# Queries of an edge-attention kernel spread to the edges from three bf16 parts a node, stacked in the contraction

### What is the reference?

```python
q = (x @ Wq + bq).reshape(N, H, D)
k = (x @ Wk + bk).reshape(N, H, D)
v = (x @ Wv + bv).reshape(N, H, D)
e = (edge_attr @ We).reshape(-1, H, D)
k_e = k[src] + e
v_e = v[src] + e
alpha = einsum('ehd,ehd->eh', q[dst], k_e) / sqrt(D)
a = exp(alpha - segment_max(alpha, dst)[dst])
attn = a / segment_sum(a, dst)[dst]
out = segment_sum(attn[:, :, None] * v_e, dst)
# gate with x @ Wskip + bskip, layer norm, relu, residual, layer norm
```

### What does the change do?

The query table holds three bf16 rows a node: the query rounded to bf16, the rest rounded to bf16, and the rest of that. Beside the rows of the table stage and of the 44 later units, ScalarE rounds twice and VectorE subtracts twice for them. Each step of 1,024 edges is cut in four quarters of 256 edges; each has its own range of 42 nodes, beginning at the node of its first edge, so 126 rows of bf16, one load each. The one-hot matrix nodes x edges becomes bf16 with the node's one in three partitions (the distance is scaled by three, and the partition's number is rounded down to a multiple of three), and one matmul a tile, bf16 on bf16 with a contraction of 126, gives the f32 sum of the three parts in PSUM. The relative node numbers are counted from the quarter's first node, and the test that decides between the fast path and the general one now asks that every quarter spans fewer than 42 nodes. Loads of windows go from one or two a step (252 in all) to four a step (784 in all).

```diff
-EDGE_ROWS = 9
+EDGE_ROWS = 13
+QUARTERS = 4
+QUARTER = 256
+Q_NODES = 42
+Q_ROWS = 126
...
-        q_tab = nc.dram_tensor("q_tab", (ROWS, C), F32).ap()
+        q_tab = nc.dram_tensor("q_tab", (ROWS, QC), BF16).ap()
+        q_parts = q_tab.rearrange("n (k c) -> (n k) c", c=C)
...
-        q_win = sb("q_win", [P, 4, C])
-        hot_ne = sb("hot_ne", [P, 4, EDGES_G])
+        q_win = sb("q_win", [P, 2 * QUARTERS, C], BF16)
+        hot_ne = sb("hot_ne", [P, 4, EDGES_G], BF16)
+        q_made = sb("q_made", [P, 4, 2, Q_PARTS, C], BF16)
...
-            return 16 * sum(parts(p) for p in range(q % 2, q + 1, 2))
+            return 16 * QUARTERS * (q // 2 + 1)
...
-                if r < Q_ROUNDS:
-                    sp.dma_start(ahead_rows[:, r:r + 1, :], q_ahead[:, r, :, :].rearrange("p b c -> p (b c)").unsqueeze(1)
-                                 ).then_inc(ahead_st, 16)
+                if r == 11:
+                    sp.wait_ge(qleft_ok, 3)
+                    for k in range(Q_ROUNDS):
+                        sp.dma_start(ahead_rows[:, k:k + 1, :],
+                                     ahead3[:, k, :, :, :].rearrange("p b a c -> p (b a c)").unsqueeze(1)
+                                     ).then_inc(ahead_st, 16)
...
-                sp.wait_ge(qrow_ev, r - Q_AHEAD + 1)
-                sp.dma_start(q_rows(r), q_made[:, r % 4, 0:q_blocks(r), :]).then_inc(qrow_st[r % 4], 16)
+                sp.wait_ge(qleft_ok, 2 * (r - Q_AHEAD) + 5)
+                n = q_blocks(r)
+                sp.dma_start(q_rows(r), q_made[:, r % 4, 0:n, :, :].rearrange("p b a c -> p b (a c)")
+                             ).then_inc(qrow_st[r % 4], 16)
...
             def load_queries(q):
+                firsts_of = [sp.value_load(dst_all[0:1, q * TILES_Q + 2 * k:q * TILES_Q + 2 * k + 1], min_val=0, max_val=N_NODES)
+                             for k in range(QUARTERS)]
                 for u in range(parts(q)):
-                    nodes[2 * q + u] = window(2 * q + u)
+                    nodes[2 * q + u] = firsts_of[2 * u]
                 if q >= 2:
                     sp.wait_ge(q_ok, 2 * q - 2)
-                for u in range(parts(q)):
-                    sp.dma_start(q_win[:, 2 * (q % 2) + u, :], q_tab[bass.ds(nodes[2 * q + u], P), :]
+                for k in range(QUARTERS):
+                    sp.dma_start(q_win[0:Q_ROWS, QUARTERS * (q % 2) + k, :], q_parts[bass.ds(firsts_of[k] * Q_PARTS, Q_ROWS), :]
                                  ).then_inc(qw_ld[q % 2], 16)
...
-                    if q - 4 in build:
-                        store_queries(build[q - 4])
...
                         store_first(q - 4)
+                    if q - 4 in build:
+                        store_queries(build[q - 4])
...
                 for t in range(TILES_G):
-                    mm = pe.matmul(q_ps[u][:, t * P:(t + 1) * P], hot_ne[:, 2 * par + u, t * P:(t + 1) * P],
-                                   q_win[:, 2 * par + min(u, parts(q) - 1), :], start=True, stop=True)
+                    mm = pe.matmul(q_ps[u][:, t * P:(t + 1) * P], hot_ne[0:Q_ROWS, 2 * par + u, t * P:(t + 1) * P],
+                                   q_win[0:Q_ROWS, QUARTERS * par + 2 * u + t // 2, :], start=True, stop=True)
...
-                               bias=neg_id[:, :]).then_inc(disten_ok, 1)
+                               bias=neg_id[:, :], scale=float(Q_PARTS)).then_inc(disten_ok, 1)
...
             def queries_out(r):
-                act.wait_ge(qrow_mm, r - Q_AHEAD + 1)
-                if r >= Q_AHEAD + 4:
+                k = r - Q_AHEAD
+                act.wait_ge(qrow_mm, k + 1)
+                if k >= 2:
+                    act.wait_ge(qleft_ok, 2 * k + 1)
+                n = q_blocks(r)
+                act.copy(q_full[:, r % 2, 0:n, :], xr_to[:, 0:n, 0:C]).then_inc(qrow_ev, 1)
+
+            def query_high(r):
+                k = r - Q_AHEAD
+                act.wait_ge(qrow_ev, k + 1)
+                if k >= 4:
                     act.wait_ge(qrow_st[r % 4], 16 * len(range(r - 4, Q_AHEAD - 1, -4)))
                 n = q_blocks(r)
-                act.copy(q_made[:, r % 4, 0:n, :], xr_to[:, 0:n, 0:C]).then_inc(qrow_ev, 1)
+                act.copy(q_made[:, r % 4, 0:n, 0, :], q_full[:, r % 2, 0:n, :]).then_inc(qcast_ok, 1)
+
+            def query_middle(r):
+                act.wait_ge(qleft_ok, 2 * (r - Q_AHEAD) + 4)
+                n = q_blocks(r)
+                act.copy(q_made[:, r % 4, 0:n, 1, :], q_full[:, r % 2, 0:n, :]).then_inc(qcast_ok, 1)
...
+                if q - 1 in build:
+                    query_high(build[q - 1])
...
+                    query_middle(build[q - 1])
...
-            rows4 = dst_rows_f.rearrange("p (g e) -> p g e", e=EDGES_G)
+            dve.wait_ge(qcast_ok, 1)
+            dve.tensor_tensor(q_ahead[:, :, :, :], q_ahead[:, :, :, :], ahead3[:, :, :, 0, :], ALU.subtract
+                              ).then_inc(qleft_ok, 1)
+            for r in range(6, 7):
+                table_rows(r)
+            rows8 = dst_rows_f.rearrange("p (g e) -> p g e", e=QUARTER)
             dve.wait_ge(cast_ok, 3)
-            dve.tensor_tensor(rel_rows[:, :].rearrange("p (g e) -> p g e", e=EDGES_G), rows4,
-                              group_base.unsqueeze(2).to_broadcast([HALF, 4, EDGES_G]),
+            dve.tensor_tensor(rel_rows[:, :].rearrange("p (g e) -> p g e", e=QUARTER), rows8,
+                              quarter_base.unsqueeze(2).to_broadcast([HALF, 8, QUARTER]),
                               ALU.subtract).then_inc(row_cast, 1)
...
+            dve.scalar_tensor_tensor(over[:, 1, :], highs[:, :], float(1 - Q_NODES), quarter_base, ALU.add, ALU.subtract
+                                     ).then_inc(gap_ok, 1)
...
+            def query_rest(r):
+                dve.wait_ge(qcast_ok, 2 * (r - Q_AHEAD) + 3)
+                n = q_blocks(r)
+                dve.tensor_tensor(q_full[:, r % 2, 0:n, :], q_full[:, r % 2, 0:n, :], q_made[:, r % 4, 0:n, 0, :],
+                                  ALU.subtract).then_inc(qleft_ok, 1)
...
+            def query_low(r):
+                dve.wait_ge(qcast_ok, 2 * (r - Q_AHEAD) + 4)
+                n = q_blocks(r)
+                dve.tensor_tensor(q_made[:, r % 4, 0:n, 2, :], q_full[:, r % 2, 0:n, :], q_made[:, r % 4, 0:n, 1, :],
+                                  ALU.subtract).then_inc(qleft_ok, 1)
...
+                if q - 2 in build:
+                    query_low(build[q - 2])
+                if q - 1 in build:
+                    query_rest(build[q - 1])
...
+                dve.wait_ge(ahead_st, 16 * Q_ROUNDS)
+                dve.tensor_scalar(kve[:, 3, 0, 0, 0:Q_NODES], iota_n[:, Q_PARTS:Q_ROWS + 1:Q_PARTS], part_id[:, 0:1],
+                                  float(-Q_PARTS), ALU.is_le, ALU.mult).then_inc(rowid_ok, 1)
+                dve.wait_ge(rowid_ok, 1)
+                dve.tensor_reduce(neg_id[:, :], kve[:, 3, 0, 0, 0:Q_NODES], AX_X, ALU.add).then_inc(rowid_ok, 1)
...
-    edges[:HALF, 5:7] = group[[starts[before(g // 2) + min(g % 2, parts(g // 2) - 1)] for g in range(GROUPS)]].reshape(HALF, 2, 2)
-    edges[:HALF, 7:9] = np.append(group[1:], 2 * ROWS).reshape(HALF, 2, 2)
+    quarter = dst[::QUARTER]
+    edges[:HALF, 5:9] = quarter.reshape(HALF, 4, 2)
+    edges[:HALF, 9:13] = np.append(quarter[1:], 2 * ROWS).reshape(HALF, 4, 2)
```

More of the change, by code:

```diff
@@ L76 @@
 BIAS_K = 3
+Q_PARTS = 3
+QC = Q_PARTS * C
 STAGES = ("xr", "seen", "gate", "keep", "mix", "inv1", "off1", "unit", "turn", "bend", "lift", "back", "rows", "spread", "inv2",
@@ L229, in build @@
         edge_f = sb("edge_f", [FP, EDGE_ROWS, FK])
-        highs = sb("highs", [HALF, 4])
-        over = sb("over", [HALF, 4])
+        highs = sb("highs", [HALF, 8])
+        over = sb("over", [HALF, 2, 8])
         gaps = sb("gaps", [FP, 2, FK])
@@ L250, in build @@
         g_q = kv[:, 0, 1, 0:C]
+        g_q3 = kv[:, 0, 2, 0:QC // 2].bitcast(BF16)
         g_ea = ea[:, 0, 0:P]
@@ L254, in build @@
         g_dst_f = prod[:, 1, P:2 * P]
-        g_same = hot_ne[:, 0, 0:P]
-        g_apart = hot_ne[:, 0, P:2 * P]
-        g_before = hot_ne[:, 0, 2 * P:3 * P]
+        g_same = hot_en[:, 0, 0, :]
+        g_apart = hot_en[:, 0, 1, :]
+        g_before = hot_en[:, 0, 2, :]
         g_own = kve[:, 0, :, :, :].rearrange("p t a c -> p (t a) c")
@@ L274, in build @@
         dst_rows_f = logit[0:HALF, 2 * PAIR:4 * PAIR]
-        group_base = edge_f[0:HALF, 5:7, :].rearrange("p a k -> p (a k)")
-        group_next = edge_f[0:HALF, 7:9, :].rearrange("p a k -> p (a k)")
+        quarter_base = edge_f[0:HALF, 5:9, :].rearrange("p a k -> p (a k)")
+        quarter_next = edge_f[0:HALF, 9:13, :].rearrange("p a k -> p (a k)")
         carve = [0]
@@ L317, in build @@
         xq = xt_buf[:, :, :].rearrange("p s n -> p (s n)")[:, 0:4 * UW].rearrange("p (s n) -> p s n", s=4)
-        q_made = tab_buf[:, :, :, :].rearrange("p s b c -> p (s b c)")[:, 0:4 * UW].rearrange(
-            "p (s b c) -> p s b c", s=4, c=C)
```

(58 more changed lines are left out.)

### What does the profiler show before the change?

The page is one execution under the profiler, slowest core; times in us unless marked ns, Lnnn a source line. Parts: engine busy times, 40 slices in busy tenths (PEclk is TensorE's granted clock), DMA queues, the critical chain, the costliest instruction groups (busy, mean ns, idle before and its releaser), DMA issues.

```text
span 2487.8 us, 35080 instructions
## 1 busy us (share of the span) xinstructions
PE 1767.1 (71%) x10434; PEld 1598.3 (64%) x10434; DVE 1721.5 (69%) x2897; ACT 805.6 (32%) x1889; POOL 1487.5 (60%) x1580
## 2 busy tenths in 40 slices
PE   6576777777777777777777776777766776677773
PEld 5466666667666666676666665666666666666662
DVE  6465666666666676676676776777767777787786
ACT  0122222222222232333333333333333344433445
POOL 0466666666666666666666666666666666666640
PEclk9688888888888788777877888888888878888885
DMA  8655556555555555555555555555555666666641
GB/s 299 236 185 182 191 182 198 190 178 193 180 168 168 163 183 167 169 182 158 183 173 167 184 167 181 177 171 183 179 183 180 193 191 184 197 187 184 195 140 47
DMA packets 231807, 449.01 MB, mean 180 GB/s; under 512 B 42082, under 2 KB 151752, under 8 KB 218974
## 3 DMA queue, kind: packets, MB, share of 16 engines
q1 hardware_dynamic: 156304, 241.36, 29.2%
q0 software_dynamic: 75312, 205.36, 27.4%
HBM read 404.57 MB, written 41.99 MB: 179 GB/s over the span
## 4 chain that ended last, share of the span: by engine, by line
DVE 40%; issue 26%; another core or an unknown queue 15%; ACTq 5%; ACT 4%; SPq 3%; DMA 3%; PE 2%; DVEq 2%; POOL 0%; POOLq 0%
DVE kve L1494 11%; DVE hot_en L1552 7%; DVE prod L1505 7%; DVE logit L1514 5%; ACTq L1166 5%; DVE wv L1542 2%; DVE logit L1592 1%; DVEq L1541 1%; DMA row_b<-rel_row 1%; SPq L588 1%; DMA xt_buf<-xT 1%; DVE logit L1612 1%; ACT hot_ne L1153 1%; DVE kve L1489 1%
## 5 line engine op out<-in xcount | busy, mean ns | idle before, releaser
L784 POOL DMA_INDIRECT kv<-kv_tab,src_all x1498 | 1417.4, 946 | 732.6 <-issue 403.4
L1020 PE MATMUL sum_ps<-wv,hot_en 128*128 128x136 f32 x3136 | 581.1, 314 | 429.2 <-issue 405.1
L1020 PEld LDWEIGHTS sum_ps<-wv,hot_en 128*128 128x128 f32 x3136 | 472.9, 212 | 490.3 <-issue 482.6
L908 PE MATMUL q_all<-q_win,hot_ne 128*128 128x128 f32 x3136 | 451.7, 306 | 4.4 <-DVE prod L1505 2.4
L908 PEld LDWEIGHTS q_all<-q_win,hot_ne 128*128 128x128 f32 x3136 | 441.7, 225 | 8.0 <-issue 7.7
L1505 DVE TENSOR_TENSOR prod<-q_all,kve 128x1024 f32<-128x1024 f32 x196 | 240.0, 1224 | 265.5 <-remote 247.8
L1168 ACT ACTIVATE wt_ps<-logit,used_b 128x64 f32<-128x64 f32 x196 | 62.2, 318 | 1103.1 <-issue 868.2
L1494 DVE TENSOR_TENSOR kve<-kv,e_ps 128x768 f32<-128x768 f32 (+1 forms) x392 | 407.2, 1080 | 7.2 <-issue 7.2
L893 PE MATMUL e_ps<-we,tab_buf 128*128 128x128 f32 x1568 | 304.7, 361 | 88.3 <-issue 70.1
L893 PE MATMUL e_ps<-we,ea 128*128 128x128 f32 x1568 | 311.9, 373 | 65.5 <-issue 50.3
L893 PEld LDWEIGHTS e_ps<-we,tab_buf 128*128 128x128 f32 x1568 | 280.3, 269 | 117.9 <-issue 110.0
(11 more groups left out here) (151 smaller groups left out, 1097.4 us busy)
## 6 DMA issues: line engine op xcount, KB each, us to landing
ea<-eaT SPq DMA_DIRECT2D x49, 1024.0 KB
row_b<-rel_row SPq DMA_DIRECT2D x98, 512.0 KB
tab_buf<-eaT SPq DMA_DIRECT2D x49, 1024.0 KB
kv<-kv_tab,src_all POOLq DMA_INDIRECT x1498
q_win<-q_tab SPq DMA_DIRECT2D x252, 64.0 KB
sum_tab<-sums SPq DMA_DIRECT2D x251, 59.5 KB
kv_tab<-tab_buf SPq DMA_DIRECT2D x33, 384.0 KB, 3.8
logit<-sum_tab SPq DMA_DIRECT2D x49, 136.0 KB
```

The lines of the kernel that those rows point to most:

```text
L784: pool.indirect_dma_start(out=head_rows(q) if u == t == 0 else kv[:, s, t, :], out_offset=None, in_=kv_tab[:, :], in_offset=bass.IndirectO ...
L908: mm = pe.matmul(q_ps[u][:, t * P:(t + 1) * P], hot_ne[:, 2 * par + u, t * P:(t + 1) * P], q_win[:, 2 * par + min(u, parts(q) - 1), :], st ...
L1020: mm = pe.matmul(sum_ps[1 if wide else u][:, 0:AC], hot_en[:, 2 * par + u, t, :], wv[:, 2 * par + u, t, :], start=(t == 0 and not (wide an ...
```

### How long did it take before?

| | |
|---|---|
| time, median of three runs | 2490.47 us (2489.84 to 2490.88) |
| the profiled execution's own time | 2489.67 us |
| its span in the trace | 2487.8 us |
| PE (TensorE matmul) busy | 1767.1 us, 71%, 10434 records |
| PEld (TensorE weight load) busy | 1598.3 us, 64% |
| DVE (VectorE) busy | 1721.5 us, 69%, 2897 instructions |
| ACT (ScalarE) busy | 805.6 us, 32% |
| POOL (GpSimd) busy | 1487.5 us, 60% |
| mean granted TensorE clock | 0.817 of full speed |
| DMA packets | 231807, 42082 of them under 512 B |

### What was predicted before the run?

The prediction took TensorE, stalls included, as the bound, with GpSimd as the floor near 2070 us. It summed 2490 - 226 - 60 + 25 = 2229 us and predicted 2230 us, range 2110 to 2390, faster with 0.88.

### What happened to the run time?

The edit cost 4.7% of the run time.

| | before | after |
|---|---|---|
| median time | 2490.78 us (2488.09 to 2496.88, 10 runs) | 2609.09 us (2593.53 to 2635.02, 10 runs) |
| span of the profiled execution | 2487.8 us | 2619.5 us |
| TensorE busy, records | 1767.1 us, 10434 | 1523.3 us, 8866 |
| VectorE busy | 1721.5 us | 1751.6 us |
| mean granted TensorE clock | 0.817 | 0.745 |

The ratio is 1.0469 (95% interval 1.0442 to 1.0497): slower by 118 us, where 260 us less had been forecast. One of the ten runs of after, 2635.02 us, counts as slow, and the ratio leaves it out.

What follows compares the result with a forecast made beforehand.

Steps and rivals of the forecast that it cites:

- TensorE, 9.0 us busy a step with its stalls on top: In the 196 steps over 1,024 edges: TensorE's 9.0 us of work a step, stalls included, is the bound.
- GpSimd's 418 us of remote waits: First gather of each step: GpSimd is held back by TensorE's query spread of two steps earlier, 2.1 us a step.
- 226 us off for half of the spreads' records: TensorE's query spreads: 3,136 records become 1,568, their 451.7 us fall to about 226 us, on the path: -226 us.
- 60 us off for fewer stalls between TensorE's instructions: TensorE ahead of the node sums: fewer instructions take about one in seven of 405 us of stalls, -60 us.
- 25 us for the loads and the extra small operations: Added cost: 784 window loads in place of 252, and small operations on ScalarE and VectorE, charged +25 us.
- the load traffic on SyncE as the strongest way to a slower kernel: SyncE's 2.7 more loads a step bring data late by 0.3 us a step, about 2550 us; slower had chance 0.09.
- 35 us of busy time an engine: ScalarE and VectorE: two small operations each in 44 steps, about 35 us busy an engine, mostly in idle time.
- Crowded DMA engines, the other half of the feared way: DMA engines: some 66,000 more packets bring queries and gathered rows late, about 2550 us; slower had chance 0.09.

### Why was the prediction wrong?

**The forecast took TensorE, 9.0 us busy a step with its stalls on top, as what sets the step. It wasn't.** (The 9.0 us are the whole kernel's busy time over 196 steps. In steps 4 to 194 it was 8.6 us for TensorE and 8.3 for VectorE, of a step of 11.9 us and not 11.7.) A step, 1,024 edges, was eight gathers of GpSimd, 9.7 us from the first's start to the last's end, and a pause of 2.2 us behind them: 11.9 us, with 90% of the steps between 11.83 and 12.04. With 784 more f32 spreads the kernel before took 2473.3 us instead of 2457.7, 16 us more where TensorE's busy time grew by some 102 us. With the changed kernel's four loads of query windows a step reading fixed rows of the table, so that their addresses needn't be worked out, TensorE was busy for 209 us less than before the change and the time was 23 us longer, not shorter. With one gather a step left out the kernel before took 2230.8 us instead of 2493.7, 1.36 us for each gather, which fits gathers as the bound; it doesn't prove it alone, as TensorE's busy time and stalls fell by about as much.

**It read GpSimd's 418 us of remote waits as time in which TensorE was late, that a faster TensorE would give back. The rows were right and their meaning wrong.** GpSimd waited for a spread whose matmuls had ended 6.1 us (median) before its signal was seen, and the signal came 1.95 us (1.86 to 2.07) after the last gather, in 193 of 194 cases in the pause. A wait that ends at the same distance from the waiter's own last instruction isn't set by the producer's speed. After the change it still came 1.91 us after (median). With the wait taken out of the kernel before, so that GpSimd didn't wait for the spread, the time was 2901.6 instead of 2493.7 us. In that trace 16 gathers often followed one another, and TensorE issued one instruction in 0.70 us for about half of such a stretch, so the pause seems to be what lets TensorE run.

**It took 226 us off for half of the spreads' records.** The size was more than right: busy time fell from 451.7 to 148.4 us, 303 us, and all of it was off the path. Part was given back on TensorE itself: the granted clock stood at half, 1.2 GHz, for 1336 us of the run after the change and for 911 us before, and the node sums, unchanged, took 661.8 us of busy time instead of 581.1. The lower clock showed little price in the end time: with the changed kernel's four window loads a step at fixed rows of the table the clock was as low (0.743) and the time within 0.9% of before, so no more than 23 us are left for it.

**It took 60 us off for fewer stalls between TensorE's instructions.** They fell by far more, from 405 to 167 us ahead of the node sums, and gave nothing: the stalls are for the most part one instruction in 0.70 us while GpSimd gathers, and they lay in the time that the gathers take anyway.

**It charged 25 us for the loads and the extra small operations, and named the load traffic on SyncE as the strongest way to a slower kernel. That way is the one that came, at 76 to 93 us of the 118.** This is the main cause of the measured loss. Four loads of query windows, each with an address read from a node number, make 30.9 instructions a step on SyncE, where there were 12.7, and 36.1 where there were 24.1 (steps from 140 on, with two windows of sums). From about the fifth gather of a step on SyncE often gets only one of them out in 0.70 us, so four loads took up to 8.5 us (3.1 in the median, 1.6 with fixed addresses), and the row numbers and the stores of the sums behind them in the queue came late. The steps from 140 on went from 11.99 to 13.82 us, 101 us in all, while those of 60 to 140, with their 30.9 instructions, went from 11.89 to 12.02 only. Two runs show it from both sides. With the loads at fixed rows, the same in number and bytes, but one instruction each where there were six, the changed kernel took 2516.6 us where before took 2493.7 (ratio 1.0094 instead of 1.0469). With four node numbers and four loads a step put into the kernel before, with the f32 rows and the long spreads as they were, it took 2569.9 us (ratio 1.0300). The forecast saw the way, gave it 0.3 us a step for about 2550 us, and held it unlikely; its 25 us had no term for the register work of an address, nor for how slowly SyncE issues beside the gathers. The small operations were put at 35 us of busy time an engine; VectorE's busy time grew by 30 us and ScalarE's by 22.

**Crowded DMA engines, the other half of the feared way, are not needed for the loss:** the queue's share of the engines went from 29.2% to 30.7% with 73,472 packets more, and the run with the loads at fixed rows kept all of them and lost 0.9%.

**Open:** the last 23 us of the 118. They stay with the loads at fixed rows, and grow to 2.6% when a gather is taken away as well, in the steps from 140 on (11.50 against 10.62 us). One thing in the traces goes with them. In the kernel before, with or without the eighth gather, with four loads or with more spreads, GpSimd's pause was there in every step from 4 on. In the kernels with the short spreads it was missing at times, and two steps' gathers ran together, as the wait for the spread was over before the last gather had ended or at most 0.3 us behind it. That was so in 9 places with the loads at fixed rows (24 to 28 us for two steps that take 23.8 otherwise; the steps around them hold 14 of the 23 us), in 25 places with a gather less, and in 17 of the full change. If it is the shorter spread that brings the signal early, then the saving itself costs time; no run tested this. The rounding and subtracting for the three parts, the lower clock and the small packets were not told apart either. What is left of SyncE's stream is hardly the reason in the late steps: it is 13.8 instructions a step where 12.7 were (steps 60 to 100), but 21.9 where 24.1 were (150 to 190). Nor do the runs say by what way the gathers slow the issue on SyncE and TensorE: that it goes with them was seen, in its place in the step and in what happened when the wait was taken away, the path was not.

### What carries over to other kernels?

Before an engine's saved time is put into a sum, ask of each wait what its end keeps a fixed distance to: if it ends 1.95 us after the waiter's own last instruction in nearly every step, the producer's speed won't shorten it. Take the period of the steps from the start times of the engine with the steadiest rhythm, and see which engine's work and fixed pause fill it (9.7 + 2.2 of 11.9 us here), however low its busy share (60% here). Then change one engine's work by itself: 102 us more of TensorE's cost 16 us here, which told more than the run with a gather less, where TensorE's time moved too. And count what a change adds in instructions to the queue that issues the transfers, register work for dynamic addresses included, with the slowest rate that the trace shows for that queue as the upper bound, not in bytes or in issues at the median. Here 31 instructions a step cost 0.1 us a step and 36 cost 1.8.

### What did the runs show of the hardware that was not expected?

- While GpSimd issues indirect gathers in a row, the sequencers of SyncE (from about the fifth gather on) and TensorE (from about the sixth, before the change) fall to one instruction in 0.70 us for stretches, register operations, weight loads and matmuls alike. VectorE and ScalarE don't: they have 11 and 7 such intervals in the trace of before, against 269 and 561, and while TensorE stood in that rhythm 224 of 253 instructions of VectorE, its sequencer's included, started less than 0.5 us after the one before. Where 16 gathers ran in a row, TensorE needed 1.4 us for a weight load and a matmul over much of the second half.
- TensorE's records don't show when its semaphore is seen: 6.1 us (median) lay between the spread's last matmul and the update, which came 1.95 us after the last gather.
- A wait that looked like a cost was worth 408 us: without GpSimd's wait for the query spread the kernel before took 2901.6 us instead of 2493.7.
- A bf16 spread with its contraction of 126 left one record where an f32 one left two, and 148.4 us of busy time for 1,568 of them where the f32 ones had 451.7 us, at a lower granted clock (0.745 against 0.817).
